# Attention scores with a zero-padded Q: 64-row matmuls become 128-row matmuls

## What was changed

Each head's 64 rows of Q are copied into a 128-row tile whose other 64 rows are zero. Two such tiles alternate, one for even heads (data in rows 0 to 63) and one for odd heads (rows 64 to 127), so the zeros are written once for each sequence. The scores matmul takes all 128 partitions of K, that is both heads of the pair, as its stationary operand, and the padded tile as its moving one; the zeros remove the other head's share. Head h+1 is staged on VectorE at the start of head h, once the matmuls of head h-1 that read the same tile are done.

```diff
+qh = [at1.enter_context(nc.sbuf_tensor(f"qh{s}{i}", [128, T], BF16))
+      for i in range(2)]
+vop(VE.memset(qh[0][64:128, :], 0.0))
+vop(VE.memset(qh[1][0:64, :], 0.0))
+qhdone = {}
+
+def stage_qh(h):
+    poff_ = 64 * (h % 2)
+    qt_ = h // 2
+    qhdone[h] = vop(VE.tensor_copy(
+        out=qh[h % 2][poff_:poff_ + 64, :],
+        in_=Q[poff_:poff_ + 64, T * qt_:T * qt_ + T]))
+
+stage_qh(0)
+stage_qh(1)
...
 for h in range(H):
     qtile = h // 2
     poff = 64 * (h % 2)
+    if h >= 1 and h + 1 < H:
+        VE.wait_ge(st.h, qkdone[(h - 1, 15, 1)])
+        stage_qh(h + 1)
     for j in range(16):
...
+                if j == 0 and half == 0:
+                    TE.wait_ge(sv.h, qhdone[h])
                 mi = None
                 for k_, c in enumerate(chs):
                     a = max(512 * c, 128 * j)
                     b = 512 * c + 512
                     o = 512 * k_ + (off0 if c == cs[0] else 0)
                     mi = TE.matmul(
                         out=S_half[half][:, o:o + b - a],
-                        lhsT=K[poff:poff + 64,
-                               T * qtile + 128 * j:T * qtile + 128 * j + 128],
-                        rhs=Q[poff:poff + 64,
-                              T * qtile + a:T * qtile + b],
+                        lhsT=K[:, T * qtile + 128 * j:
+                               T * qtile + 128 * j + 128],
+                        rhs=qh[h % 2][:, a:b],
                         start=True, stop=True)
```

More of the change, by code:

```diff
@@ L310, in build_nc @@
                                  for i in range(2)]
+                            qh = [at1.enter_context(
+                                nc.sbuf_tensor(f"qh{s}{i}", [128, T], BF16))
+                                for i in range(2)]
[10 more added lines that the diff above has]
+                            stage_qh(1)
                             dstage = [at1.enter_context(
```

## The program it belongs to

```python
# x: (16, 2048, 1024); 16 heads, d_k = 64
q, k, v = (proj_heads(x, w, 16) for w in (Wq, Wk, Wv))       # b h s d
scores = einsum('bhqd,bhkd->bhqk', q, k) / sqrt(64) + causal_mask
attn = softmax(scores, axis=-1)
out = einsum('bhqk,bhkd->bhqd', attn, v)
x = layernorm(x + out @ Wo.T)
r = sigmoid(xr @ W_r); k2 = relu(xk @ W_k)**2                 # xr, xk: x mixed with the token before
x = layernorm(x + r * (k2 @ W_v))
```

## Where the time went without the edit

| what | before |
|---|---|
| median time | 3486.73 us (3465.15 to 3508.32, 2 runs) |
| profiled execution | 3487.55 us, span 3486.4 us |
| spans of the 8 cores | 3456.9 to 3486.4 us |
| mean granted TensorE clock of the cores | 0.635 to 0.644 |
| TensorE busy | 2265.4 us (65%) |
| VectorE busy | 1320.7 us (38%) |
| ScalarE busy | 1011.8 us (29%) |

### Profiler output for the unedited kernel

How to read it: one execution, slowest core, us unless ns; L and a number is a source line. 1 busy time by engine, 2 the same in 40 slices (tenths; PEclk the granted TensorE clock), 3 DMA queues, 4 the chain that set the end, 5 groups by cost and what they waited for, 6 DMA issues and landing times.

```text
span 3486.4 us, 28885 instructions; the slowest of 8 cores (3456.9 to 3486.4 us)
## 1 busy us (share of the span) xinstructions
PE 2265.4 (65%) x7282; PEld 831.0 (24%) x7360; DVE 1320.7 (38%) x2822; ACT 1011.8 (29%) x1385; POOL 40.8 (1%) x81
## 2 busy tenths in 40 slices
PE   3446877777777773652754887777777775637545
PEld 3333431111111111221222332111111111212212
DVE  2333333333333363344342333333333353433433
ACT  0000004444444401323321002444444421223233
POOL 1110000000000000000000000000000000000000
PEclk8558995555555556876876996555555555658667
DMA  5554000000000003101103010000000003011010
GB/s 169 169 164 133 29 19 3 4 4 4 4 3 4 4 3 120 49 0 49 49 0 133 25 37 7 4 4 4 4 4 4 4 4 121 1 49 49 0 49 25
DMA packets 35452, 131.26 MB, mean 38 GB/s; under 512 B 8800, under 2 KB 13024, under 8 KB 32480
## 3 DMA queue, kind: packets, MB, share of 16 engines
q0 software_dynamic: 11088, 73.41, 6.6%
q1 hardware_dynamic: 24208, 56.00, 5.1%
HBM read 93.47 MB, written 31.46 MB: 36 GB/s over the span
## 4 chain that ended last, share of the span: by engine, by line
PE 56%; DVE 20%; DMA 9%; issue 8%; ACT 6%; DVEq 1%; ACTq 0%; SPq 0%; POOL 0%; POOLq 0%
PE PV L326 15%; PE S L397 12%; PE qk L249 7%; PE kp L719 4%; PE v L766 3%; PE vv L268 3%; DMA x<-x 2%; PE pp L127 2%; DMA xs<-x 2%; PE bc L474 2%; PE op L618 2%; ACT P L423 2%; PE tf L670 2%; PE rp L747 2%; DVE dg L359 2%
## 5 line engine op out<-in xcount | busy, mean ns | idle before, releaser
L423 ACT ACTIVATE P<-S,eb 128x1024 bf16<-128x1024 f32 (+7 forms) x512 | 378.9, 740 | 1521.5 <-DVE eb L296 781.7
L326 PE MATMUL PV<-P,V 128*65 128x512 bf16 (+3 forms) x1280 | 560.2, 560 | 307.6 <-DVE P L442 301.6
L397 PE MATMUL S<-Q,K 64*128 64x512 bf16 (+3 forms) x1280 | 551.2, 545 | 58.3 <-ACT P L423 52.5
L431 ACT ACTIVATE P<-S,eb 128x512 bf16<-128x512 f32 (+1 forms) x384 | 316.3, 824 | 3.2 <-issue 0.6
L437 DVE TENSOR_TENSOR P<-P,tr 128x128 bf16<-128x128 bf16 x512 | 115.5, 226 | 528.6 <-ACT P L423 489.1
L326 PEld LDWEIGHTS PV<-P,V 128*65 128x65 bf16 x1280 | 151.2, 152 | 677.0 <-issue 666.1
L249 PE MATMUL qk<-xf,sl 128*128 128x512 bf16 x1000 | 234.7, 397 | 19.6 <-DVE xf L231 18.7
L618 PE MATMUL op<-fs,O 128*128 128x512 bf16 x498 | 145.5, 460 | 154.7 <-DVE x L630 100.8
L719 PE MATMUL kp<-xk,fs 128*128 128x512 bf16 x498 | 137.6, 440 | 159.8 <-DVE xk L698 158.3
L397 PEld LDWEIGHTS S<-Q,K 64*128 64x128 bf16 x1280 | 115.2, 114 | 483.4 <-issue 475.0
L127 PE MATMUL pp<-idf_s,wst 128*128 128x128 f32 x448 | 105.5, 418 | 151.5 <-DMA wst<-wo 22.1
(11 more groups left out here) (81 smaller groups left out, 1919.8 us busy)
## 6 DMA issues: line engine op xcount, KB each, us to landing
xs<-x SPq DMA_DIRECT2D x32, 512.0 KB, 4.3
fs<-wscr POOLq DMA_DIRECT2D x8, 2048.0 KB, 22.4
x<-x SPq DMA_DIRECT2D x32, 512.0 KB, 5.3
y<-x SPq DMA_DIRECT2D x32, 512.0 KB, 2.9
wscr<-wasm POOLq DMA_DIRECT2D x7, 2048.0 KB, 9.6
sl<-wscr POOLq DMA_DIRECT2D x6, 2048.0 KB, 24.8
wst<-wq POOLq DMA_DIRECT2D x8, 512.0 KB, 3.9
wst<-wk POOLq DMA_DIRECT2D x8, 512.0 KB, 4.3
```

Source lines behind the costliest of these rows:

```text
L326: mi = TE.matmul(out=PV_ps[0:65, a:b], lhsT=Vp[:, 1040 * jj + 65 * h:1040 * jj + 65 * h + 65], rhs=P[jj % 2][0:128, a - 128 * jj:b - 128 * ...
L397: mi = TE.matmul(out=S_half[half][:, o:o + b - a], lhsT=K[poff:poff + 64, T * qtile + 128 * j:T * qtile + 128 * j + 128], rhs=Q[poff:poff ...
L423: ai = SE.activation(out=P[j % 2][:, 0:szA], in_=S_half[0][:, off0:off0 + szA], func=AF.Exp, bias=ebias[:], scale=0.125)
L431: ai = SE.activation(out=P[j % 2][:, szA:szA + szB], in_=S_half[1][:, 0:szB], func=AF.Exp, bias=ebias[:], scale=0.125)
```

## Forecast, written ahead of the run

The prediction took TensorE, at half its clock, to set the pace in attention. From 3487 us it took off 320 for a faster clock and added 30 for the copies: about 3190 us, range 3020 to 3490.

## Measured

The edit saved 5.2% of the run time.

| what | before | after |
|---|---|---|
| median time | 3486.09 us (10 runs, 3465.15 to 3587.89) | 3298.94 us (12 runs, 3289.06 to 3381.69) |
| ratio after / before | | 0.9483, 95% interval 0.9444 to 0.9522 |
| spans of the cores, profiled execution | 3456.9 to 3486.4 us | 3274.2 to 3287.9 us |
| mean granted TensorE clock of the cores | 0.635 to 0.644 | 0.731 to 0.750 |
| first attention stage ends (reciprocal of the denominators) | 1234.6 us | 1139.6 us |

The change made the kernel 5.2% faster, 180 us by the ratio (0.0517 x 3486).

What follows compares the result with a forecast made beforehand.

Steps and rivals of the forecast that it cites:

- The clock does not follow busy time: TensorE: projections with 128x128 operands, 87% busy, ran at clock 1.00; 64x64 broadcasts, 96% busy, stayed at 0.50.
- PV and idle time would keep the clock from staying up: Attention: PV keeps 65 columns and a fast TensorE idles more, so the clock falls back part of the time.
- take three quarters: 320 us: Both attention stages: of a gain up to 430 us, three quarters expected, 320 us, as the clock falls back at times.
- the 470 us of matmuls: Chain of waits of an attention stage: PV 35.3% and scores 29.4%, halved at clock 1.00, gaining 235 us a stage.
- up to 430 us: Both attention stages: gain at clock 1.00, each ending near 500 to 520 us because exponentials and epilogue do not shorten.
- about 16%: VectorE epilogue's share of an attention stage's chain of waits, 118 us, which does not get shorter.
- The gain from a shared array shape: Attention: possible smaller gain from scores and PV sharing one shape; a four-matmul group takes about 0.1 us over its columns.
- The copies at 20 to 40 us: VectorE in attention: 32 added 64x2048 copies, at most 2.7 us each, 87 us in all; perhaps 20 to 40 reach the path.
- The strongest way to the other side: Attention: clock stays at 0.51 because of zero rows or PV, and copies ahead of the masks delay PV; then about 3530 us.

## Afterwards

### Why the prediction was right, and where its sum was off

**The main cause is TensorE's granted clock in attention.** In shares of 2.4 GHz it went from 0.51, all but steadily at the 1.2 GHz level, to 0.74, a mixture of both levels, and a 512-column scores matmul from 621 to 492 ns, because the scores matmuls now run over 128 rows of the array, and the kernel went from 3486 to 3299 us (ratio 0.9483). Five kernels carry this. With the scores over 65 rows and nothing else different from the change, save that odd heads used the even head's data, the clock was 0.60 and the ratio 0.9667; the other 63 rows (and the odd heads' own data) made it 0.74 and 0.9483. With the staging copies alone, scores still over 64 rows, the clock was 0.51 and the time 0.6% longer. With scores and PV both over 65 rows, which gives them one row shape (both over more than half of the array's rows, if barely) but uses few rows (and leaves 63 keys of each tile out of PV's sums), the clock was 0.50 and the ratio 0.9879. With the first scores matmul of each key tile put back to 64 rows, so that the row shape changes as often as before, the clock was still 0.72 and the ratio 0.9592. In the kernel before, with PV widened from 65 to 128 columns and the scores left at 64 rows, the clock was 0.52 and the ratio 0.9927.

**The sum of the 5.2%.** Between the kernel with scores and PV both over 65 rows (0.9879, clock 0.50) and the change (0.9483, clock 0.74) the row shape is uniform in both: 0.040, about 138 us (give or take 27), is the clock. Between the copies alone (1.0056) and that same kernel (0.9879): 0.018, about 60 us (give or take 26), is the uniform row shape. The copies take back 0.0056, about 20 us. 138 + 60 - 20 = 178 us, by construction near the 180 us measured. The other order, from the copies alone to the kernel with the first scores matmul put back to 64 rows, gives the clock 1.0056 - 0.9592 = 0.046, about 160 us. The 20 us between the two orders are within the noise, and the clock is the larger part either way. They are not wholly separate: with the scores over 64 rows and then over 65, all else alike, the clock rose from 0.51 to 0.60, so the uniform shape brings some clock too.

**The clock does not follow busy time: right.** The argument came from a projection with full operands at 1.00, 87% busy, beside 64x64 broadcasts at 0.50, 96% busy. After the change the broadcasts are 98% busy (42.26 of 43 us) and still at 0.50. The Trainium skill, page "TensorE: Matmul & The Clock Gate", section "What's actually happening", has the gate set by how busy TensorE has been recently; read as the busy share of the profile, these rows disagree, and the measurement decides: attention was busy 75% of the window at 0.51 (428.56 of 570 us) and 65% at 0.74 (368.58 of 570 us). The 65% is in part what the faster clock left of the work, so the broadcasts are the cleaner case.

**PV and idle time would keep the clock from staying up: the level was right, the share laid on PV's columns was not shown.** The clock is 0.74, with stretches at 1.00 and at 0.50. But widening PV to all 128 columns in the old kernel moved the clock from 0.51 to 0.52 only. Whether it would in the changed kernel wasn't tried. Idle time was not varied either: the stretch at 0.50 from 820 us opens behind a wait of 3.79 us for the mask, which fits, and shows no more than that.

**The term that was mis-sized: "take three quarters: 320 us".** Measured: a net gain of 180 us, and about 210 us (0.0602 x 3486) for the 128-row form without the copies. The sum halved the 470 us of matmuls on the chain of each stage, let the exponentials and the epilogue keep a little of that as a floor ("up to 430 us" for both stages), and took three quarters of the rest for a clock that falls back part of the time. Two things in it were off.

First, the clock gave less. The 512-column matmuls became 21 and 23% shorter (621 to 492 ns, 626 to 480 ns). That is 0.42 to 0.47 of a halving and not 0.75; 430 us by that factor is about 180 to 200 us.

Second, the other engines came back as more than a floor. In the first stage matmuls were 65.9% of 709 us of the chain of waits, 467 us, and became 41.1% of 614 us, 252 us: 215 us left the chain. But the stage got only 95 us shorter, so 120 us came back: exponentials went from 5.3% to 14.1% (38 to 87 us), VectorE's listed lines from 19.1% to 28.8% (135 to 177 us), issue time from 8.0% to 13.8% (57 to 85 us). That is 49 + 41 + 28 = 118 of the 120 us. Seen from TensorE, its busy time fell by 135 us (529 to 394) and its idle time grew by 40 (180 to 220). The scores, exp, mask and PV of a key tile wait for one another, so once matmuls are short, ScalarE and VectorE are exposed far from the point where either is saturated (ScalarE 330 of 614 us). (The prediction's "about 16%" for the epilogue is 14.4% by the lines that it read, or 18.6% with the masks, and its 726 us of the second stage hold some 12 us of projections; little hangs on either.)

**The gain from a shared array shape: right, and left out of the sum.** A change of row shape costs 0.11 to 0.16 us a group, because the first weight load of the next group can't run ahead. The shape changes 30 times a head, 960 times in all, so that would be about 130 us; about 60 us was measured. Where TensorE waits for exp or mask anyway, nothing is lost, but it did so only 123 times in the first stage of the kernel before, against 480 changes, so part of the difference stays open.

**The copies at 20 to 40 us: right, from a wrong bound.** One takes 689 ns, not up to 2.7 us; all 32 take 22 us of VectorE. Copies alone made the kernel 20 us slower; leaving them out of the 128-row form made it about 30 us faster, which is not clear of noise. Much of the cost is not in the copies between heads but at the start of each stage, where the first scores matmul waits for two memsets of 1.77 us and the first copy: TensorE waited 24.8 us there in the two stages together. Before the change it also waited there, for the first exp, so the net delay is smaller: the first exp now starts 17.4 us after the last group of projections starts, against 10.7 us before, some 13 us over both stages. The prediction had no term for this.

**The strongest way to the other side** was that the zeros or PV would hold the clock at 0.51. With real data in all 128 rows and no zeros the clock was 0.74 as well.

### What to carry to other kernels

Look at the granted clock of each stage beside the shapes of its matmuls. A stage that TensorE limits, that is busy and still at 0.50, and that contracts over 64 rows, may gain from zero rows that change nothing in the result: it did here, for about 20 us of staging. Size the gain by a clock that mixes both levels, not by the full one: the matmuls here became a fifth to a quarter shorter. And don't count the other engines as a floor alone: in a loop where engines wait for each other, here over half of what left the chain came back as their latency.

### What was not expected of the hardware

- A 65th row, which is zero, gave scores and PV one row shape and let weights load ahead; with PV over 128 rows it also came with a clock of 0.60 instead of 0.51. With PV over 65 rows too, the clock was 0.50. So PV's rows bear on the clock as well; why the uniform shape let it rise from 0.51 to 0.60 is open.
- Columns behaved unlike rows: PV at 128 columns in place of 65 left the clock at 0.52 with scores over 64 rows. A load of the 128x128 weights took 121 ns, less than one of 128x65 (152 ns).
- Putting 29% of the scores columns back to 64 rows cost the clock only 0.02 (0.72 against 0.74).
- A VectorE copy of 64x2048 bf16 within SBUF takes 689 ns, as long as one of 64x512 from PSUM (683 ns).
